# The attention stage's layer norm on VectorE, four operations with a mean and a factor per partition, in place of two operations of GpSimd

**Profiler page.** One profiled execution on the slowest core, in us unless ns is written; L12 is line 12 of the kernel. 1 busy time (PEld: TensorE's weight loads), 2 busy tenths in 40 slices (PEclk: granted clock), 3 DMA queues, 4 the chain that ended last, 5 costly groups with the idle time before them and its releaser, 6 DMA issues.

```text
span 389.2 us, 16955 instructions
## 1 busy us (share of the span) xinstructions
PE 366.2 (94%) x6676; PEld 315.4 (81%) x6676; DVE 301.2 (77%) x925; ACT 218.4 (56%) x358; POOL 228.1 (59%) x304
## 2 busy tenths in 40 slices
PE   7958999999999999999999999988797999999995
PEld 6846888888888888888888888766787898989895
DVE  6886799898898898988988988884256675657666
ACT  3315656566556646656565665553671757566670
POOL 5672465855856757658558653575383656566242
PEclk9979999999999999999999999999896999999999
DMA  6623232342242242232323120100001001010102
GB/s 168 162 78 81 73 99 60 89 105 56 74 114 54 67 114 49 79 85 67 90 63 79 37 57 18 43 3 2 2 1 56 27 29 54 27 54 27 56 27 83
DMA packets 56503, 24.42 MB, mean 63 GB/s; under 512 B 28752, under 2 KB 54288, under 8 KB 56464
## 3 DMA queue, kind: packets, MB, share of 16 engines
q1 hardware_dynamic: 55072, 23.41, 23.7%
q10 hardware_dynamic: 1392, 0.46, 0.6%
HBM read 11.27 MB, written 4.19 MB: 40 GB/s over the span
## 4 chain that ended last, share of the span: by engine, by line
PE 77%; DVE 12%; issue 4%; POOL 2%; DMA 2%; ACT 1%; DVEq 1%; SPq 0%; POOLq 0%; ACTq 0%
PE ps_o L953 16%; PE ps_o L1103 14%; PE ps_s L915 10%; PE ps_q L892 8%; PE ps_q L936 7%; PE ps_q L883 3%; PE ps_s L900 3%; DVE nmax L661 3%; PE ps_q L941 2%; PE ps_s L972 2%; PE ps_s L923 2%; PE ps_q L972 2%; PE ps_q L973 2%; PE ps_q L1117 2%; PE ps_s L973 2%
## 5 line engine op out<-in xcount | busy, mean ns | idle before, releaser
L470 ACT ACTIVATE prob<-ps_q,exp_sb 128x512 f32<-128x512 f32 x128 | 92.5, 774 | 88.1 <-PE ps_q L941 79.9
L661 DVE TENSOR_REDUCE nmax<-ps_s 128x8 f32<-128x512 f32 x128 | 82.3, 685 | 8.2 <-PE ps_s L915 5.1
L953 PE MATMUL ps_o<-v_b,prob 128*64 128x54 f32 x2048 | 79.5, 226 | 0.0
L953 PEld LDWEIGHTS ps_o<-v_b,prob 128*64 128x64 f32 x2048 | 67.3, 137 | 12.8 <-issue 2.9
L1103 PE MATMUL ps_o<-wdT,h 128*128 128x128 f32 x480 | 61.7, 290 | 2.7 <-DVE ctx_in L839 2.7
L1103 PEld LDWEIGHTS ps_o<-wdT,h 128*128 128x128 f32 x480 | 59.1, 204 | 3.3 <-ACT h L522 2.7
L915 PE MATMUL ps_s<-km,qm 128*128 128x256 f32 x256 | 51.8, 319 | 5.4 <-DVE nmax L661 4.1
L915 PEld LDWEIGHTS ps_s<-km,qm 128*128 128x128 f32 x256 | 36.0, 190 | 20.0 <-DVE v_b L652 7.8
L346 POOL TENSOR_TENSOR X<-X,attn 128x256 f32 (+1 forms) x32 | 23.3, 728 | 47.2 <-DVE attn L685 46.8
L936 PE MATMUL ps_q<-qm,km 32*64 32x256 f32 x1024 | 43.1, 391 | 1.6 <-DVE w_nthr L715 0.8
L415 POOL TENSOR_TENSOR rt<-mean_sq,half_exp 128x4 f32<-128x4 f32 x16 | 27.9, 1747 | 22.3 <-DVE mean_sq L806 22.1
(11 more groups left out here) (138 smaller groups left out, 704.4 us busy)
## 6 DMA issues: line engine op xcount, KB each, us to landing
X<-in_x SPq DMA_DIRECT2D x16, 256.0 KB, 2.9
ctx_in<-in_ctx SPq DMA_DIRECT2D x16, 256.0 KB, 3.2
qm<-q SPq DMA_DIRECT2D x64, 64.0 KB, 2.1
km<-k SPq DMA_DIRECT2D x61, 64.0 KB, 2.0
out<-ctx_in SPq DMA_DIRECT2D x15, 256.0 KB, 2.3
mask_rep<-in_mask_BxS_ik SPq DMA_DIRECT2D x32, 64.0 KB, 3.1
wu_in<-in_L_ffn_w_up SPq DMA_DIRECT2D x1, 256.0 KB, 5.7
wd_in<-in_L_ffn_w_down SPq DMA_DIRECT2D x1, 256.0 KB, 6.8
```

The lines of the kernel that those rows point to most:

```text
L470: act.activation(prob[:, b].rearrange("p n s -> p (n s)"), ps_q[:, 512 * b:512 * b + 512], ACT.Exp, scale=cols[:, 0:1], bias=cols[:, 1:2]) ...
L661: dve.tensor_reduce(nmax[:, :, :, a], ps_s[:, 512 * (a % 2):512 * (a % 2) + 512].rearrange("p (h b s) -> p h b s", h=2, b=UB), AX.X, ALU.m ...
L953: last = pe.matmul(ps_o[64 * b:64 * b + 64, 512 * pair + 64 * n:512 * pair + 64 * n + VW], prob[:, pair * 2 + b, n, :], v_b[parity][:, at: ...
```

**Old kernel.**

- time, median of 3 runs (lowest to highest): 388.92 us (387.68 to 393.62)
- the profiled execution: its time, its span: 391.03 us, 389.2 us
- mean granted clock of TensorE, share of full speed: 0.977
- busy: TensorE, weight load: 366.2 us (94%), 315.4 us (81%)
- busy: VectorE: 301.2 us (77%)
- busy: ScalarE: 218.4 us (56%)
- busy: GpSimd: 228.1 us (59%)
- chain that ended last: TensorE, VectorE, GpSimd: 77%, 12%, 2%

**Reference program.**

```python
def _layernorm(x, axis=-1, eps=1e-05):
    m = jnp.mean(x, axis=axis, keepdims=True)
    v = jnp.var(x, axis=axis, keepdims=True)
    return (x - m) / jnp.sqrt(v + eps)
...
    x = x + jnp.tanh(g_xattn[0]) * _L0_xattn_ref(_layernorm(x, axis=-1), ctx_1024, ctx_1024, mask_BxS2_ik0, ...)
    x = x + jnp.tanh(g_ffn[0]) * _L0_ffn_ref(_layernorm(x, axis=-1), L0_ffn_w_up, L0_ffn_w_down)
```

**Change tried.** GpSimd still computes the factor of every group, and still applies the norm for group 0. For groups 1 to 15 VectorE applies it, with one operation for each of the group's four pairs: subtract the mean, multiply by the factor, both taken per partition. Group 1 is done after the copy of the biases, group 2 ahead of the weight thresholds, and group g + 3 in step g, between the first two maxima of the next unit and a normalisation.

```diff
--- before.py
+++ after.py
@@ -311,13 +311,13 @@
             def layer_norm(g, parity):
 
                 norm_factor(g, parity)
-                pool.tensor_tensor(ln_c[:, :, :], X[:, bass.ds(g * GP, GP), :],
-                                   ln_mv[parity][:, :, 0:1].to_broadcast([P, GP, P]), ALU.subtract).then_inc(s_centred, 1)
-                pool.wait_ge(s_ln, g * LN_STEPS + LN_STEPS)
-                pool.wait_ge(s_centred, g + 1)
-                need(pool, s_xT_ps, g - 1)
-                pool.tensor_tensor(xn[parity][:, :, :], ln_c[:, :, :],
-                                   ln_rs[:, :].unsqueeze(2).to_broadcast([P, GP, P]), ALU.mult).then_inc(s_xn, 1)
+                if isinstance(g, int) and g == 0:
+                    pool.tensor_tensor(ln_c[:, :, :], X[:, bass.ds(g * GP, GP), :],
+                                       ln_mv[parity][:, :, 0:1].to_broadcast([P, GP, P]), ALU.subtract).then_inc(s_centred, 1)
+                    pool.wait_ge(s_ln, LN_STEPS)
+                    pool.wait_ge(s_centred, 1)
+                    pool.tensor_tensor(xn[parity][:, :, :], ln_c[:, :, :],
+                                       ln_rs[:, :].unsqueeze(2).to_broadcast([P, GP, P]), ALU.mult).then_inc(s_xn, 1)
 
             def key_columns(g, parity):
 
@@ -564,6 +564,15 @@
                     last = dve.bn_aggr(ln_mv[parity][:, t, :], ln_stats[parity][:, t, :])
                 last.then_inc(s_stats, 1)
 
+            def normalise_rows(g, parity):
+
+                dve.wait_ge(s_ln, g * LN_STEPS + LN_STEPS)
+                need(dve, s_xT_ps, g - 1)
+                for t in range(GP):
+                    last = dve.tensor_scalar(xn[parity][:, t, :], X[:, g * GP + t, :], ln_mv[parity][:, t, 0:1],
+                                             ln_rs[:, t:t + 1], ALU.subtract, ALU.mult)
+                last.then_inc(s_xn, 1)
+
             def masked_means(g, parity):
 
                 dve.wait_ge(d_ld[parity], loaded(g, parity, 48))
@@ -628,6 +637,7 @@
 
             dve.wait_ge(s_wT_ps, 2)
             dve.tensor_copy(b_c[:, :, :].rearrange("p i a -> p (i a)"), ps_o[:, 512:512 + 2 * HQ]).then_inc(s_bc, 1)
+            normalise_rows(1, 1)
             dve.memset(v_b[0][:, :], 0.0).then_inc(s_vzero, 1)
             by_batch = exp_all[:, :, :].rearrange("p (t b) i -> p t b i", b=2)
             for b in range(2):
@@ -745,6 +755,7 @@
             dve.wait_ge(s_hl0, 1)
             split_maxima(0)
             take_maxima(0, 0)
+            normalise_rows(2, 0)
             weight_thresholds()
 
             def step(g, parity):
@@ -783,6 +794,8 @@
                     dve.wait_ge(f_bn, g)
                 if more:
                     maxima(u + 2, (0, 1))
+                if ahead:
+                    normalise_rows(g + 3, 1 - parity)
                 normalise(u, 0, 1)
                 if more:
                     maxima(u + 2, (2, 3))
```

**Outcome.** The kernel now needs 2.1% more time.

The changed kernel takes 396.35 us (median of 4 runs, 395.99 to 400.48), against 389.85 us in the runs of the kernel before taken beside it (387.68 to 393.62). The ratio is 1.021, 95% interval 1.0158 to 1.0262: slower, but with an interval that lies on both sides of 2%. The ratios in this document are taken from executions in a like state of the clock, so they differ a little from the quotients of the medians (here 1.017). The profiled execution took 395.99 us, its span is 394.2 us, and its mean granted clock 0.976.

What follows compares the result with a forecast made beforehand. TensorE was taken to bound the kernel with 94% of the span, VectorE right beside it in the attention stage. 388.9 + 1.3 (13 steps) + 1.2 (start) = 391.4 us, range 388.3 to 396.0.

Steps and rivals of the forecast that it cites:

- GpSimd's saving alone is worth nothing: Attention stage: GpSimd loses two large operations per group but mostly waits for `attn` and `ln_mv`, so that alone saves nothing.
- Four pipelined operations at 0.12 to 0.18 us each: VectorE, per group: four new 128x128 operations between the first two maxima and the normalisation, 0.6 us with their two waits.
- The slack is the 0.52 us of idle time: VectorE's chain in each step: idle 0.33 and 0.19 us absorb most, leaving about 0.1 us before `v_b`, 1.3 us over 13 steps.
- At the start, two sets of four at 0.6 us each: Start: groups 1 and 2 have no slack, ahead of the `v_b` memset and the threshold; each adds about 0.6 us, 1.2 us.
- The feed-forward stage is unchanged.: Feed-forward stage: claimed unchanged, with no term in the sum.
- The slower way: Four operations cost 0.87 us plus 0.1 us waits: 0.45 us in 13 steps, 1.9 us at start, 396.7 us; over 2% slower: 0.09.
- The rows show equal times beside a busy and an idle GpSimd.: VectorE: equal times in the rows speak against GpSimd's traffic slowing it now, which a faster kernel would need; over 2% faster: 0.03.

**Why the prediction was wrong.**

The main cause of the slowdown is VectorE's longer chain, in two places: at the start it cost 2.3 us in the trace of the changed kernel (2.8 us in the one with only groups 1 and 2 on VectorE), and in the steps 0.26 us each, 3.1 us over 12 steps. At the start a stretch of TensorE at half clock came on top, some 2.4 us. With 0.3 us for group 3's operations the start lost 4.99 us, of the 8.1 us that the attention stage lost in this trace. With VectorE normalising only groups 3 to 15, in the steps, the kernel took 391.52 us against 389.44 us before (ratio 1.0045, interval 1.0002 to 1.0088); with only groups 1 and 2, at the start, 395.44 us (ratio 1.0146, interval 1.0055 to 1.0237); with all of them the ratio is 1.021. The intervals of the two parts overlap, so the times alone do not show which part is larger.

- *GpSimd's saving alone is worth nothing, and no new wait for it arises in the steps.* Right for the steps: GpSimd lost 30.3 us of busy time, and they came no sooner by it. At the start GpSimd did its mixes earlier by it: one VectorE operation on the chain (the cast of `pick`), beside which they had run, took 0.52 us less, and the four new ones, beside which they now ran, took longer.
- *Four pipelined operations at 0.12 to 0.18 us each, 0.6 us in all.* This step failed. One takes 342 ns, and they start 0.26 us apart: 1.11 us for four, 1.01 us added to the chain. The estimate scaled down an operation of 512 columns that took 451 ns, though the better row stood beside it: four statistics of the same 128 columns took 0.87 us. The trace of the kernel before also had one `TENSOR_SCALAR` of 128x128 (`wvT`, its input in PSUM), which took 0.34 us.
- *The slack is the 0.52 us of idle time before VectorE copies the transposed maxima and before its next reciprocal, and the loss reaches TensorE through the value block.* Wrong in place and in size. The first wait that binds is that of TensorE's transposes of the maxima, which had 0.85 us in hand, 0.79 us of it to be used. The four operations delayed the maxima by 1.02 us, and the step grew by 0.23 us in the rows of the half step, 0.26 us over 12 steps, where 0.1 us was forecast. Run with eight operations per step, each step grew by another 0.99 us, nearly the whole of the second four: the slack was gone.
- *At the start, two sets of four at 0.6 us each, 1.2 us.* This is the step that cost most. The places were right, on the chain that ended last, but the first set took 2.22 us of the chain, because GpSimd, rid of the norm's two operations, went on at once to its two mixes (0.61 and 1.56 us) and ran them beside it. With those mixes held back the same four took 1.11 us and the start was 1.5 us shorter. The second set took 1.11 us. Against the two stands 0.52 us that the cast of `pick` gained once the mix was out of its way. A trace with only these two sets on VectorE has the start 2.78 us longer.
- *Nothing was said of TensorE's clock.* In the changed kernel it fell to the 1.2 GHz level (granted 0.50 from 36 to 40 us), behind a wait of 1.83 us for the thresholds where 0.80 us was waited before. From its first query scores to group 2's transposes it took 4.67 us against 3.67, and from there to group 3's 16.37 against 14.70. With extra matmuls in TensorE's waits the clock stayed at 1.00 and the same stretches took 3.69 and 14.97 us. So some 2.4 us of the start's loss hang on the clock. Why it fell stays open: the same four transposes of group 2 took 1.05 us, at half clock, in all three traces of kernels with the whole change and without these extra matmuls, but 0.60 us in the one with only groups 1 and 2 on VectorE, whose wait for the thresholds was as long (1.82 us).
- *The feed-forward stage is unchanged.* In code, yes; in the two traces compared the part behind group 15 gave 2.74 us back. The kernel before had a stretch at half clock there (granted 0.50 from 294 to 300 us), which the changed one had not. That is a chance of the two executions and no gain of the change: of six further traces, two have the long form of this part (over 159 us) and four the short one (under 156 us), with and without the change.
- *The slower way: 0.87 us and 0.1 us of waits, 0.45 us a step and 1.9 us at the start, 396.7 us.* Its time came out, and its price of the operations was nearly right (0.97 against 1.01 us), but the terms of its sum were not, so that the time fits is luck: the steps cost 0.26 us, not 0.45, the start lost 4.99 us in the trace, not 1.9, and the end gave 2.74 us back.
- *The rows show equal times beside a busy and an idle GpSimd.* The rows given with the prediction hold none of GpSimd. In the trace it is true of the statistics (four took 0.87 us at 11.41 us with GpSimd idle, and at 130.19 us beside its two operations of the norm), and drawn too wide. VectorE's `f_var` of 8 columns took 0.45 us in the kernel before, ending at 135.47 us with GpSimd's residual (134.71 to 135.44), and 0.17 us after, with no GpSimd operation beside it.

The Trainium skill, "SBUF — State Buffer", section "SBUF: two separate sides", says that VectorE in a mode with two ports and GpSimd take a shared pair of ports by an exclusive lock, and that the loser waits for the whole instruction. The run with the mixes held back agrees as far as the delay goes (2.31 us beside GpSimd, 1.11 us alone); that the ports were the cause no run shows by itself. The Trainium skill, "VectorE: DVE Perf Modes", section "Mode 2×_2P — use both read ports for one tensor", names `tensor_scalar` from SBUF as an operation of that kind; that the four used this mode no run here shows by itself.

**What to carry to other kernels.**

Price a short operation by a row of the same number of columns, not by scaling down a long one: here 128 columns took 342 ns, and a comparison of 512 columns, four times as many, only 451 ns. Look for the first wait in program order that the delay reaches (here TensorE's, for the maxima), not for the idle times further down the chain. When work leaves an engine, ask what that engine will do instead in the same microsecond, and look at the start by itself: with only those on VectorE, two of fifteen groups cost 2.8 us there, nearly as much as the other thirteen in the steps (3.1 us over 12 steps of the two traces compared).

**What the runs showed of the hardware.**

- Four operations of subtract and multiply with two scalars per partition, 128x128 in float32, took 1.11 us with GpSimd idle and 2.31 us beside two mixes of GpSimd (the longest single one 856 ns, against 342 ns in the median).
- The change also took such an overlap away: the cast of `pick`, at the start, took 0.81 us beside GpSimd's mix in the kernel before and 0.29 us in the changed kernel, where the mix had ended. Three traces have it beside the mix (0.81 to 0.86 us) and five do not (0.29 us each). That GpSimd is the reason was tested for the four operations only.
- A filler matmul of the identity in float32 shows as two records, and 28 of them took 6.4 us at full clock, 0.23 us each.
